# An attention block: values in two passes with v's halves side by side, and softmax sums moved off the values product

**Trace summary.** The page is one execution under the profiler, slowest core; times in us unless marked ns, Lnnn a source line. Parts: engine busy times, 40 slices in busy tenths (PEclk is TensorE's granted clock), DMA queues, the critical chain, the costliest instruction groups (busy, mean ns, idle before and its releaser), DMA issues.

```text
span 4597.6 us, 72732 instructions
## 1 busy us (share of the span) xinstructions
PE 4454.5 (97%) x18984; PEld 3495.5 (76%) x18984; DVE 3466.6 (75%) x5841; ACT 2945.0 (64%) x5513; POOL 1138.6 (25%) x777
## 2 busy tenths in 40 slices
PE   7999999999999999999999999999999999999998
PEld 6777777777777777777777777777777777777776
DVE  5877877678677776877878777777777777777786
ACT  5766756667566675766757567566675666657565
POOL 2222312223122231222312223122231222312222
PEclk9999999999999999999999999999999999999998
DMA  2112111121111211112111121111212112111121
GB/s 75 44 40 62 39 46 41 40 60 40 53 34 40 59 44 56 28 40 60 42 59 27 39 63 41 59 28 38 62 43 59 29 36 62 41 58 35 32 62 38
DMA packets 179955, 213.09 MB, mean 46 GB/s; under 512 B 95408, under 2 KB 96944, under 8 KB 179504
## 3 DMA queue, kind: packets, MB, share of 16 engines
q1 hardware_dynamic: 179504, 207.74, 17.2%
HBM read 105.40 MB, written 34.08 MB: 30 GB/s over the span
## 4 chain that ended last, share of the span: by engine, by line
PE 80%; DVE 6%; issue 6%; DMA 5%; ACT 1%; POOL 0%; SPq 0%; DVEq 0%; ACTq 0%; POOLq 0%
PE ps_p L842 22%; PE ps_m L875 9%; PE ps_o L918 8%; PE ps_o L925 8%; PE ps_o L919 8%; PE ps_s L902 8%; PE ps_s L903 8%; PE ps_s L842 8%; DMA res<-rcp_dram 3%; DVE top_half L668 2%; DMA rcp_dram<-rcp_sp 2%; DVE p_lo L707 2%; PE ps_p L881 1%; DVE acc L771 1%; DVE k_low L653 1%
## 5 line engine op out<-in xcount | busy, mean ns | idle before, releaser
L668 DVE TENSOR_REDUCE top_half<-ps_m 128x1 f32<-128x512 f32 x2048 | 1383.7, 685 | 450.7 <-PE ps_m L875 438.7
L531 ACT ACTIVATE p_hi<-ps_s 128x512 fp32r<-128x512 f32 x2048 | 1223.6, 597 | 630.0 <-PE ps_s L903 607.4
L451 POOL TENSOR_TENSOR p_lo<-p_raw,p_hi 128x512 fp32r<-128x512 f32 x512 | 781.8, 1527 | 2219.7 <-ACT p_raw L539 2217.0
L539 ACT ACTIVATE p_raw<-ps_s 128x512 f32<-128x512 f32 x2048 | 1218.7, 595 | 20.3 <-DVE p_lo L707 20.3
L707 DVE TENSOR_TENSOR p_lo<-p_raw,p_hi 128x512 fp32r<-128x512 f32 x1536 | 1130.6, 738 | 66.3 <-issue 34.2
L902 PE MATMUL ps_s<-q_both,k_twice 128*128 128x512 f32 x2048 | 831.6, 406 | 51.4 <-issue 50.5
L918 PE MATMUL ps_o<-p_hi,v_hi 128*128 128x512 f32 x2048 | 815.3, 398 | 20.6 <-DVE res L698 20.6
L925 PE MATMUL ps_o<-p_lo,v_hi 128*128 128x512 f32 x2048 | 817.1, 399 | 7.3 <-DVE p_lo L707 7.2
L875 PE MATMUL ps_m<-k_twice,q_both 128*128 128x512 f32 x2048 | 807.5, 402 | 6.4 <-DVE top_half L668 3.6
L903 PE MATMUL ps_s<-q_shift,k_low 65*128 65x512 f32 x2048 | 813.4, 397 | 0.0
L919 PE MATMUL ps_o<-p_hi,v_lo 128*128 128x512 f32 x2048 | 809.9, 395 | 0.0
(11 more groups left out here) (91 smaller groups left out, 4567.1 us busy)
## 6 DMA issues: line engine op xcount, KB each, us to landing
acc<-in_x_dram SPq DMA_DIRECT2D x66, 512.0 KB, 4.8
k_twice<-k_twice SPq DMA_DIRECT2D x256, 128.0 KB, 2.2
q_shift<-q_both SPq DMA_DIRECT2D x256, 128.0 KB
res<-rcp_dram SPq DMA_DIRECT2D x256, 128.0 KB, 3.2
out_dram<-acc SPq DMA_DIRECT2D x64, 512.0 KB, 2.9
x_raw<-in_x_dram SPq DMA_DIRECT2D x120, 256.0 KB, 3.1
q_shift<-top_row SPq DMA_DIRECT2D x256, 2.0 KB
den_sp<-den_rows SPq DMA_DIRECT2D x256, 2.0 KB, 2.0
```

The costliest lines, as they stand in the source:

```text
L451: nc.gpsimd.tensor_tensor(out=p_lo[:, g % LO_BUFS, :], in0=p_raw[:, g % RAW_BUFS, :], in1=p_hi[:, g % HI_BUFS, :].bitcast(F32), op=ALU.sub ...
L531: nc.scalar.activation(p_hi[:, g % HI_BUFS, :], ps_s[:, g % SCORE_BANKS, :], ACT.Exp, scale=SCALE).then_inc(p_hi_done, 1)
L539: nc.scalar.activation(p_raw[:, g % RAW_BUFS, :], ps_s[:, g % SCORE_BANKS, :], ACT.Exp, scale=SCALE).then_inc(p_raw_done, 1)
L668: nc.vector.tensor_reduce(out=top_half[:, h % 2, qt, kh:kh + 1], in_=ps_m[:, i % 2, :], op=ALU.max, axis=AX_X).then_inc(max_done, 1)
```

**Starting point.**

| | before |
|---|---|
| time, median of 3 runs (4606.32 to 4612.46) | 4611.42 us |
| span of the profiled execution (its own time is not listed apart from the three) | 4597.6 us |
| TensorE busy, matmuls | 4454.5 us, 18,984 |
| VectorE busy | 3466.6 us |
| ScalarE busy | 2945.0 us |
| GpSimd busy | 1138.6 us |
| TensorE's granted clock, mean | 0.990 of full speed |

**Task.**

```python
qkv = (xt @ W_qkv + b_qkv).reshape(B, N, 8, 3 * 64)
q, k, v = jnp.split(qkv, 3, axis=-1)
attn = jax.nn.softmax(jnp.einsum('bihd,bjhd->bhij', q, k) * 64 ** -0.5, axis=-1)
res = jnp.einsum('bhij,bjhd->bihd', attn, v).reshape(B, N, 512)
x = res @ W_out + b_out + xt                      # back to B, C, H, W
y = relu6(w_guide @ mean(x, (2, 3)))
x = x + relu6(batchnorm(w_fuse @ y))[:, :, None, None]
```

**Change tried.**

- v_hi and v_lo of a head stand side by side in one 128-column operand `vv`. The values take two matmuls a step (`vv` with p_hi, `vv` with p_lo); the lower and upper halves of the result are added afterwards (ScalarE copies one half to `side`, VectorE joins).
- The column of ones is gone. VectorE adds the eight p_raw blocks of a half (in a PSUM bank, `ps_t`); the sum is split in hi and lo, and two matmuls with a matrix of ones give the denominator.
- p_lo is made by GpSimd in seven steps of eight, by VectorE in the first. GpSimd also splits the sum and multiplies by the reciprocal.
- The eight banks of PSUM: scores 3 to 2, values 2 as before, maxima 2 to 1, shared bank 1 to 2, the sum of p 1.
- A q/k product of 12 matmuls, issued in one place before, is issued in six parts of two in consecutive steps; a v product in two parts. Positions in the schedule move.
- Adding the gate moves from VectorE to ScalarE; the loads and splits of x move among queues, engines and buffers (`x_raw` holds one half instead of two; three of eight loads go to `p_raw` in the seam).

```diff
-SCORE_BANKS, HI_BUFS, LO_BUFS, RAW_BUFS = 3, 4, 3, 3
+SCORE_BANKS, HI_BUFS, LO_BUFS, RAW_BUFS = 2, 4, 3, 3
-QK_AT = {0: 0, 3: 1}
+QK_PARTS = 6
+QK_EARLY_AT = {11: (0,), 12: (1,), 13: (2,), 14: (3,), 15: (4, 5)}
+QK_AT = {i: (1, i) for i in range(QK_PARTS)}
-POOL_LO = (4, 7, 10, 13)
-DEN_AT, RCP_AT, NORM_AT, RES_AT = (11, 3), (13, 5), (0, 8), (1, 9)
+SUM_SPLIT, DEN, RCP = (9, 18), (12, 22), (15, 25)
+BOTTOM, JOIN, NORM, RES = (15, 19), (16, 20), (19, 29), (20, 30)
...
-        ps_m = ctx.enter_context(nc.psum_tensor("ps_m", [P, 2, HALF], F32))
-        ps_p = ctx.enter_context(nc.psum_tensor("ps_p", [P, HALF], F32))
+        ps_t = ctx.enter_context(nc.psum_tensor("ps_t", [P, HALF], F32))
+        ps_m = ctx.enter_context(nc.psum_tensor("ps_m", [P, HALF], F32))
+        ps_p = ctx.enter_context(nc.psum_tensor("ps_p", [P, 2, HALF], F32))
...
 # GpSimd
+            def p_low(b, g):
+                pool.wait_ge(p_raw_done, n_step(b, g))
+                if g >= LO_BUFS:
+                    pool.wait_ge(pv_ps, n_step(b, g - LO_BUFS))
+                nc.gpsimd.tensor_tensor(out=p_lo[:, g % LO_BUFS, :], in0=p_raw[:, g % RAW_BUFS, :],
+                                        in1=p_hi[:, g % HI_BUFS, :].bitcast(F32),
+                                        op=ALU.subtract).then_inc(p_lo_done, 1)
+            def split_sum(b, h, half):
...
+            def normalise(b, h, half, before):
...
+                    if u % KT:
+                        p_low(b, g)
...
 # ScalarE
-                    if g >= RAW_BUFS:
...
+                    raw = p_raw[:, g % RAW_BUFS, :]
+                    if u % KT == 0:
+                        raw = ps_t[:, :]
+                        if g:
+                            act.wait_ge(p_added, n_add(b, add_of(g - 1)))
...
+                    elif g > RAW_BUFS:
+                        user = g - RAW_BUFS - ((g - RAW_BUFS) % KT == 0)
+                        act.wait_ge(p_lo_done, n_add(b, add_of(user)))
+                        act.wait_ge(p_added, n_add(b, add_of(user)))
+                    nc.scalar.activation(raw, ps_s[:, g % SCORE_BANKS, :], ACT.Exp, scale=SCALE).then_inc(p_raw_done, 1)
...
 # VectorE
+            def use_p(b, g):
...
+                if kt == 0:
...
+                    nc.vector.tensor_tensor(out=p_lo[:, g % LO_BUFS, :], in0=ps_t[:, :],
                                             in1=p_hi[:, g % HI_BUFS, :].bitcast(F32),
+                                            op=ALU.subtract).then_inc(p_lo_first_done, 1)
+                    return
+                if kt > 1:
+                    dve.wait_ge(p_added, n_add(b, add_of(g) - 1))
+                if kt == KT - 1 and g > KT:
+                    dve.wait_ge(sum_lo_done, n_head_half(b, 2 * h + half - 1))
+                nc.vector.tensor_tensor(out=p_sum[:, :] if kt == KT - 1 else ps_t[:, :], in0=ps_t[:, :],
+                                        in1=p_raw[:, g % RAW_BUFS, :], op=ALU.add).then_inc(p_added, 1)
...
 # TensorE
             def row_max(b, h, i):
...
-                if h or i >= 2:
-                    pe.wait_ge(max_done, n_max(b, h * 2 * KT + i - 2))
-                mm(ps_m[:, i % 2, :], q_both[:, h % 2, qt * P:(qt + 1) * P],
-                   k_twice[:, h % 2, half_cols[kh]], start=True, stop=True).then_inc(max_ps, 1)
+                if h or i:
+                    pe.wait_ge(max_done, n_max(b, h * MAX_UNITS + i - 1))
+                first = (4 * half + block) * P
+                mm(ps_m[:, :], q_both[:, h % 2, first:first + P], k_twice[:, h % 2, half_cols[kh]],
+                   start=True, stop=True).then_inc(max_ps, 1)
...
-                mm(to, v_hi[:, kt, cols], p_hi[:, g % HI_BUFS, :], start=(kt == 0), stop=False)
-                mm(to, v_lo[:, kt, cols], p_hi[:, g % HI_BUFS, :], start=False, stop=False)
...
-                mm(to, v_hi[:, kt, cols], p_lo[:, g % LO_BUFS, :], start=False, stop=(kt == KT - 1)).then_inc(pv_ps, 1)
+                mm(to, vv[:, kt, h, :], p_hi[:, g % HI_BUFS, :], start=(kt == 0), stop=False)
+                if kt == 0:
+                    pe.wait_ge(p_lo_first_done, n_head_half(b, 2 * h + half))
                 else:
+                    pe.wait_ge(p_lo_done, n_add(b, add_of(g)))
+                mm(to, vv[:, kt, h, :], p_lo[:, g % LO_BUFS, :], start=False, stop=(kt == KT - 1)).then_inc(pv_ps, 1)
+
+            def den(b, h, half):
+                free(1 - half)
+                pe.wait_ge(sum_lo_done, n_head_half(b, 2 * h + half))
+                mm(ps_p[:, 1 - half, :], ones[:, :], sum_hi[:, :], start=True, stop=False)
+                mm(ps_p[:, 1 - half, :], ones[:, :], sum_lo[:, :], start=False, stop=True).then_inc(den_ps, 1)
+                reader[1 - half] = (den_done, n_head_half(b, 2 * h + half))
```

More of the change, by code:

```diff
@@ L21 @@
 QKV = 3 * DK
-VW = DK + 1
+ADDS = KT - 1
 LAG = 3
-SCORE_BANKS, HI_BUFS, LO_BUFS, RAW_BUFS = 3, 4, 3, 3
+SCORE_BANKS, HI_BUFS, LO_BUFS, RAW_BUFS = 2, 4, 3, 3
 SCALE = DK ** -0.5
 BN_EPS = 1e-5
-QK_AT = {0: 0, 3: 1}
[L31 to L34, removed]
-COPY1_AT, COPY0_AT = 1, 9
-OUT_AT, LAST_OUT_AT = {7: 0, 9: 1, 11: 2, 14: 3}, {0: 0, 3: 1, 7: 2, 11: 3}
@@ new lines @@
+QK_EARLY_AT = {11: (0,), 12: (1,), 13: (2,), 14: (3,), 15: (4, 5)}
+QK_AT = {i: (1, i) for i in range(QK_PARTS)}
+QK_LOW = (2, 1)
+MAX_UNITS = 2 * KT
+MAX_AT = {4 + i: i for i in range(12)}
+MAX_LATE_AT = {i: 12 + i for i in range(4)}
+SHIFT1_AT, SHIFT0_AT = 5, 13
+COPY1_AT, COPY0_AT = 1, 9
+OUT_AT = {(h, u): (*of, m, bank) for h, of in {3: (0, 0), 4: (0, 1), 5: (1, 0), 6: (1, 1)}.items()
+          for m, (u, bank) in enumerate(((7, 0), (8, 1), (9, 0), (10, 1)))}
+OUT_AT |= {(6, u): (2, 0, m, bank) for m, (u, bank) in enumerate(((11, 0), (13, 0), (14, 1), (15, 0)))}
@@ new lines @@
+OUT_AT |= {(7, u): (2, 1, m, 1) for m, u in enumerate((1, 3, 5, 7))}
+TAIL_OUT_AT = {(h, u): (PAIRS - 1, h, m, bank) for h in range(2)
+               for m, (u, bank) in enumerate(((7, 0), (8, 1), (9, 0), (10, 1)))}
+SUM_SPLIT, DEN, RCP = (9, 18), (12, 22), (15, 25)
+BOTTOM, JOIN, NORM, RES = (15, 19), (16, 20), (19, 29), (20, 30)
+X_LOAD_AT = {6: (6, 12), 7: (1, 6, 11)}
+X_AT = {6: (10, 15), 7: (4, 9, 14)}
+X_BESIDE = 5
+GATE_AT = {(2, 3): ("gate1",), (2, 8): ("gate2",)}
+ADD_GATE_AT, STORE_AT, ACC_AT = (9, 10, 11, 12), (10, 11, 12, 13), (1, 2, 3, 4)
@@ L60, in beside, with due @@
+V_PARTS = 2
+def due(table, h, u):
+    return [(h - at // UNITS, half) for half, at in enumerate(table) if at % UNITS == u and h >= at // UNITS]
 def beside(h, u):
     items = []
[L63 to L71, removed]
+    if u in MAX_LATE_AT:
+        items.append(("max", h, MAX_LATE_AT[u]))
+    if u in MAX_AT and h + 1 < HEADS:
+        items.append(("max", h + 1, MAX_AT[u]))
@@ L75, in beside, with whole @@
         items.append(("shift", h + 1, 0))
-    return items
+    if u in QK_AT and h + 1 < HEADS:
+        items.append(("qk", h + 1, *QK_AT[u]))
+    if u in QK_EARLY_AT and h + 2 < HEADS:
+        items += [("qk", h + 2, 0, part) for part in QK_EARLY_AT[u]]
+    if (h, u) in OUT_AT:
+        items.append(("out", *OUT_AT[h, u]))
+    for of, half in due(DEN, h, u):
+        items.append(("den", of, half))
+    return items
+def whole(item):
+    return item[0] == "qk" and item[3] == QK_PARTS - 1
 def tail(h, u):
     items = []
-    if h == 0 and u in TAIL_OUT_AT:
-        items.append(("out", PAIRS - 1, *TAIL_OUT_AT[u]))
+    if (h, u) in TAIL_OUT_AT:
+        items.append(("out", *TAIL_OUT_AT[h, u]))
     if (h, u) in GATE_AT:
@@ L86, in tail, with add_of @@
     return items
[L89 to L99, removed]
+TAIL = [i for h in range(3) for u in range(UNITS) for i in tail(h, u)]
+def add_of(g):
+    h, u = divmod(g, UNITS)
+    half, kt = divmod(u, KT)
+    return (2 * h + half) * ADDS + max(kt, 1) - 1
 def attention_block_kernel(nc, x, w_qkv, b_qkv, w_out, b_out, w_guide, w_fuse, gamma, beta, mean, var, out):
@@ L239, in attention_block_kernel @@
         n_v = last(KT)
[L240 to L241 removed]
+        n_max = last(HEADS * MAX_UNITS)
+        n_add = last(2 * HEADS * ADDS)
         n_step = last(STEPS)
@@ L342, in spread_rcp @@
                 sp.wait_ge(rcp_out, n_head_half_dma(b, i))
-                sp.dma_start(res[rows(h), half, :], rcp_dram[half].partition_broadcast(DK)).then_inc(rcp_in, 16)
+                sp.dma_start(side[rows(h), :], rcp_dram[half].partition_broadcast(DK)).then_inc(rcp_in, 16)
             def store(b, m):
@@ L359, in attention @@
                             shift_operand(b, item[1], item[2])
-                        if item[0] == "qk":
+                        if whole(item):
                             twice(b, item[1], item[2])
[L362 to L370, removed]
+                    for of, half in due(DEN, h, u):
+                        spread_den(b, of, half)
+                    for of, half in due(RCP, h, u):
+                        spread_rcp(b, of, half)
+                    if prev and h == 2 and u in STORE_AT:
```

(88 more changed lines are left out.)

545 lines of the change are left out of this document (293 added, 252 removed).

**Outcome.** New time over old: 1.0096, so slower.

The changed kernel takes 4655.64 us (median of 4 runs, 4650.07 to 4659.54), the kernel before 4611.94 us (4 runs): a ratio of 1.0096, 95% interval 1.0082 to 1.0110. It is about 1% slower.

A forecast was written before the change was run, and what follows sets the result against it. TensorE, busy for 97% of the span, was taken to bound the kernel: 4611 us less 360 us for 1536 fewer matmuls gives 4251 us, and about 90 us of new waits make 4340 us, range 4240 to 4470.

The forecast's parts named there:

- The gain on TensorE: On TensorE: 2048 matmuls of p_hi by v_lo go, 512 with ones come; net 1536 fewer at 0.235 us, 360 us off.
- The load of the other engines: Busy time in the new span: VectorE near 3760 us (89%), GpSimd near 3650 us (86%), ScalarE near 3330 us.
- About 90 us of new waits: On TensorE, with fewer score and maxima banks: about 90 us of new waits, most on the maximum's bank and p_lo.
- The other side: VectorE and GpSimd slow one another, GpSimd's 1792 subtractions stretch to about 2.4 us, time near 4750 us; chance of slower 0.09.
- where the sum's split, the normalisation and the residual split come together: On GpSimd: it keeps up on average, with three steps of lag, but was expected to fall behind at this place.

**Why the prediction was wrong.**

**The main cause.** The change took 1536 matmuls from TensorE, about 355 us, and TensorE lost 396 us more than before ahead of matmuls that started late (690 against 294 us), because it now depends in each step on engines that work in order and nearly fill the step, with fewer banks between them. So the kernel became 44 us slower. The largest part is the single PSUM bank of the scores' row maxima together with VectorE's load: TensorE's loss ahead of the maxima's matmul rose from 34 to 257 us. With the sum of p left out (stand-ins of about the same length on VectorE, 4698 us), giving the free bank to the maxima made it 4593 us, giving it to the scores 4695 us; making VectorE's stand-ins short as well made it 4480 us; and moving ScalarE's split of the residual out from behind GpSimd's normalisation made that 4393 us. In the kernel before, a single maxima bank instead of two, with nothing else changed, cost 1017 us (5627 us, about a quarter of it by way of a lower clock). The three steps, 105, 113 and 87 us, give back 305 us, but end only 263 us below the changed kernel, since the run without the sum of p stood 42 us above it. They can't be set off one by one against the 396 us: some 40 of the 105 us are a clock that was lower in the run with one bank, the short stand-ins make VectorE lighter than it was before the change (3134 against 3467 us), and the later split alone, in the changed kernel itself, gave only about 15 us, with overlapping intervals. That the one bank costs, and VectorE's work with it, is shown; how the 396 us divide among the causes is not.

**The gain on TensorE: right.** The prediction took 1536 matmuls at 0.235 us, 360 us. The counts came out as said, and steps that are not held up show the price: two score, two value, one maximum and two q/k matmuls take 1.61 to 1.62 us, 0.231 us each.

**The load of the other engines: right in size.** VectorE near 3760 us was forecast and 3803 us measured, ScalarE 3330 and 3306 us. GpSimd came out lighter, 3174 us instead of 3650 us, mainly since its subtraction took 1299 ns and not 1527 ns. The adds took 692 ns where 688 ns were assumed. Two of these sums hold terms that the prediction does not write down. Two evictions of 0.6 us per half make 3252 us on ScalarE; the 64 gate additions that moved to it (74 us measured) make up the rest. The terms named for GpSimd make 3754 us; the 75 splits of x that went to VectorE, at 1.43 us each, bring that to about 3650 us.

**"About 90 us of new waits": the step that failed.** Measured are 396 us of lost time. The prediction added 90 us for all new waits of TensorE, most of them on the maximum's bank and on p_lo. The bank was the right place, with 223 us, but far too cheap, and p_lo was the wrong one: the loss ahead of the matmul that uses it is 16 us, 18 us before. The prediction gave no working for the 90 us. It compared loads with the whole span, 89% for VectorE (its own 3760 of 4251 us are 88%), and read the rest as room. Room helps only if work can be put off, and the change took that away: with one maxima bank TensorE can run ahead of VectorE by one maximum at most. The timeline of the changed kernel in steps 2 to 4 of one head shows it, VectorE and TensorE's maxima (start us, length us, engine, line, operation, then in brackets the idle time before and what ended it):

```profile
2526.46 0.75 DVE L796 SCALAR_TENSOR_TENSOR q_both<-ps_p,b_qk,q_both 64x512 fp32r<-64x512 f32 x1
2526.48 0.50 PE L1047 MATMUL ps_m<-k_twice,q_both 128*128 128x512 f32 x1
...
2527.12 0.68 DVE L872 TENSOR_TENSOR ps_t<-ps_t,p_raw 128x512 f32<-128x512 f32 x1
...
2527.84 0.69 DVE L817 TENSOR_REDUCE top_half<-ps_m 128x1 f32<-128x512 f32 x1
...
2528.56 0.76 DVE L803 SCALAR_TENSOR_TENSOR k_low<-ps_p,b_qk,k_twice 64x512 fp32r<-64x512 f32 x1
2528.58 0.50 PE L1047 MATMUL ps_m<-k_twice,q_both 128*128 128x512 f32 x1 [0.21 <-DVE top_half L817]
...
2529.35 0.70 DVE L872 TENSOR_TENSOR ps_t<-ps_t,p_raw 128x512 f32<-128x512 f32 x1
...
2529.95 0.68 DVE L817 TENSOR_REDUCE top_half<-ps_m 128x1 f32<-128x512 f32 x1
...
2530.78 0.47 PE L1047 MATMUL ps_m<-k_twice,q_both 128*128 128x512 f32 x1 [0.30 <-DVE top_half L817]
```

From one reduction to the next VectorE has three operations, 0.7 us each and one behind the other without a gap: 2.1 us, while TensorE's own work in such a step is 1.62 us. The maxima start 2.1 and 2.2 us apart: these steps go at VectorE's pace, not TensorE's. In other steps VectorE has only two such operations, but the lost time does not come back there, since TensorE's own work of 1.62 us or more stays. With the sum left out, its stand-in on VectorE and two maxima banks, the maxima of the same two steps started 1.61 and 1.70 us apart.

**The other side was named wrongly.** The prediction's way to a slower kernel was VectorE and GpSimd slowing each other until GpSimd's subtractions take 2.4 us, with a time near 4750 us (1792 x 2.4 us and 512 smaller operations of 1.29 us alone would make 4961 us, so that figure doesn't follow from its terms). The subtractions took 1299 ns, and GpSimd waited for 1026 us for ScalarE's exponentials. So the kernel did become slower, to which the prediction gave a chance of 0.09, but not in this way; TensorE's wait for GpSimd's p_lo is 2.2 us in the changed kernel (8.8 us in the weight loader's view). The waits "where the sum's split, the normalisation and the residual split come together" do exist, but through ScalarE's order, not through a late p_lo: in the kernel with light VectorE work and two maxima banks ScalarE stood for 2.50 us behind GpSimd's normalisation, and TensorE then for 1.79 us.

**Two smaller points.** The busy share hid part of the loss: TensorE is still busy for 92%, since the record of a matmul that no other follows at once counts with its full 0.4 to 0.5 us (0.245 us of busy time for each matmul, 0.235 before). The Trainium skill, "Perfetto Trace Analysis", section "Identifying the Most-Contended Engine", says that the matmul busy share is not a good measure of how close one is to the roofline; this trace agrees, with those two numbers. And the seam, the stretch between two images, grew from 33.6 to 38.2 us in the image looked at and lay between 38.1 and 38.9 us in six variants of the changed kernel, over 15 seams about 70 us. From the last score matmul of an image to the first of the next, TensorE's lost time over all 15 seams rose from 2 to 77 us, 44 us of it ahead of the maxima; with light VectorE work and two maxima banks 62 us are left. Why it stays there is open.

**What to carry to other kernels.**

When a change takes work from the engine that sets the pace and loads the others, compare their work step by step, not over the span: in each step the slowest engine counts, and what it may lag is the number of buffers between the two. Before a bank is taken from a hand-over, try that alone: here one bank fewer, with nothing else changed, made the kernel before 22% slower (a quarter of that through a lower clock), and a second bank made the changed kernel without its sum of p 2% faster. An instruction that waits for a third engine belongs as late in an engine's order as its user allows, since all that stand behind it wait too; but such a repair shows only once the larger hold is gone (moving ScalarE's split of the residual three steps later gave 87 us with light VectorE work and two maxima banks, about 15 us in the changed kernel).

**What was not expected of the hardware.**

Some of VectorE's operations whose inputs lie in SBUF alone stretch when GpSimd is busy: subtractions with two such inputs, and copies. Reductions with one SBUF input do not, and operations with a PSUM input do not. In the changed kernel the split of x, two SBUF inputs of 128x512, took twice the 738 ns that the p_lo of the kernel before took (same form), beside adds from PSUM at 692 ns. And in the run without the sum of p, with VectorE's stand-ins cut to 8 columns and two maxima banks, a copy of 8 columns took 958 ns, where a reduction of 8 columns took 155 ns (groups of VectorE, the changed kernel, then that run):

```profile
L751 DVE TENSOR_TENSOR x_lo<-x_raw,x_hi 128x512 fp32r<-128x512 f32 x75 | 110.8, 1477 | 5.1 <-ACT x_hi L555 5.1
```

```profile
L875 DVE COPY p_sum<-p_raw 128x8 f32<-128x8 f32 x256 | 245.3, 958 | 123.3 <-ACT p_raw L661 83.8 <-issue 38.2
L877 DVE TENSOR_REDUCE p_top<-p_raw 128x1 f32<-128x8 f32 x1536 | 238.7, 155 | 316.1 <-ACT p_raw L661 305.6 <-issue 0.3
```

The Trainium skill, "SBUF — State Buffer", section "SBUF: two separate sides", describes a pair of ports that VectorE (with two SBUF inputs against a GpSimd instruction that reads SBUF, or in a mode that uses two ports) and GpSimd lock for a whole instruction, while the other waits. The traces agree: of the 256 copies of 8 columns, the 22 that ran beside no GpSimd instruction took 158 ns on average and the other 234 took 1034 ns, most of them ending within 31 ns after a GpSimd instruction's end; and the reduction, with one SBUF input, is free of it (155 ns beside GpSimd, 153 ns without). So the sum of p in PSUM, which cost the maxima their bank, probably spared VectorE such stretched adds; what they would have cost was not measured. The nearest number is the first subtraction of each half, 687 ns with `ps_t` in PSUM and 753 to 880 ns in the runs that kept `ps_t` in SBUF.
